# Softmax sums divided out at the accumulator, one head at a time, and the high half of the attention output cast on ScalarE

### What does this kernel compute?

```python
xn = _layernorm(x)
qkv = xn @ W_pack                       # 16 q heads, 8 k heads, 8 v heads of 128
q, k = rope(q), conv2(rope(k));  v = conv2(v)
scores = einsum("bqhd,bkhd->bhqk", q, k) / sqrt(128)
mask = (j <= i) & (i - j < 128)
probs = softmax(where(mask, scores, min))
attn = einsum("bhqk,bkhd->bqhd", probs, v).reshape(b, s, 16 * 128) @ W_o
h1 = silu(einsum("th,ehi->eti", xn, w1)); h2 = silu(einsum("eti,eij->etj", h1, w2))
ffn = einsum("eth,te->th", einsum("etj,ejh->eth", h2, w3), gates)   # top 4 of 8 experts
return x + attn + ffn
```

### What does the change do?

GpSimd no longer multiplies the probabilities by the reciprocals of their sums; the transposes wait for the exponentials instead. The product with W_o is kept apart for the two heads, in two halves of its PSUM bank, with the same number of matmuls, and VectorE adds each half to the accumulator with a multiply by that head's reciprocal. The second of the two adds stands behind the cut of the low half. The cast of the attention output's high half moves from the head of VectorE's step to the head of ScalarE's, and the reciprocals get one slot for each tile.

```diff
--- before.py
+++ after.py
@@ -173,7 +173,7 @@
         st = sb("st", [P, 4, GROUP * P])
         low = sb("low", [P, 4, 2])
         total = sb("total", [P, 4, 2])
-        recip = sb("recip", [P, 4, 2])
+        recip = sb("recip", [P, TILES, 2])
         pt = sb("pt", [P, HALF])
         pt_hi = sb("pt_hi", [P, HALF], F32R)
         pt_lo = sb("pt_lo", [P, HALF], F32R)
@@ -246,7 +246,7 @@
 
         s_mm, before_copied, joined = sem("s_mm"), sem("before_copied"), sem("joined")
         low_done, exp_done, taps_scaled = sem("low_done"), sem("exp_done"), sem("taps_scaled")
-        recip_done, norm_done = sem("recip_done"), sem("norm_done")
+        recip_done, half_added = sem("recip_done"), sem("half_added")
         pt_mm, unfolded, pthi_done, ptlo_done = sem("pt_mm"), sem("unfolded"), sem("pthi_done"), sem("ptlo_done")
         o_mm, ohi_done, olo_done = sem("o_mm"), sem("ohi_done"), sem("olo_done")
         wo_mm, acc_done = sem("wo_mm"), sem("acc_done")
@@ -545,7 +545,7 @@
 
             def transpose_probs(g, i, u):
 
-                wait(pe, norm_done, u + 1)
+                wait(pe, exp_done, u + 1)
                 wait(pe, unfolded, units_before(g, i, u))
                 if drained(g, i):
                     wait(pe, y_done, UNITS - 2)
@@ -580,11 +580,11 @@
                 wait(pe, wolo_done, g + 1)
                 wait(pe, olo_done, u + 1)
                 wait(pe, acc_done, u)
-                terms = [(a, b, h) for h in range(GROUP)
-                         for a, b in ((ot_hi, wo_hi), (ot_hi, wo_lo), (ot_lo, wo_hi))]
-                for n, (a, b, h) in enumerate(terms):
-                    last = nc.tensor.matmul(wo_ps[:, 0:HIDDEN], a[:, i % 2, h * P:(h + 1) * P], b[:, h, :],
-                                            start=n == 0, stop=n == len(terms) - 1)
+                terms = ((ot_hi, wo_hi), (ot_hi, wo_lo), (ot_lo, wo_hi))
+                for h in range(GROUP):
+                    for n, (a, b) in enumerate(terms):
+                        last = nc.tensor.matmul(wo_ps[:, h * HIDDEN:(h + 1) * HIDDEN], a[:, i % 2, h * P:(h + 1) * P],
+                                                b[:, h, :], start=n == 0, stop=n == len(terms) - 1)
                 last.then_inc(wo_mm, 1)
 
             def hidden(unit):
@@ -804,6 +804,11 @@
                                                 accum_out=total[:, i % 4, h:h + 1])
                 last.then_inc(exp_done, 1)
 
+            def high_out(i, u):
+                wait(act, o_mm, u + 1)
+                wait(act, wo_mm, u - 1)
+                nc.scalar.copy(ot_hi[:, i % 2, :], o_ps[:, 0:GROUP * P]).then_inc(ohi_done, 1)
+
             def high_probs(g, i, u):
                 wait(act, unfolded, u + 1)
                 wait(act, o_mm, units_before(g, i, u))
@@ -844,6 +849,9 @@
                 units = [piece if piece and piece[0] == "h" else None for piece in pieces]
                 kg, kp = issued_before(g, i, 2)
                 keys = part_exists(kg) and PARTS[kp][0] == K_SLOT
+                _, i1, u1 = unit_at(g, i, -2)
+                if unit_exists(u1):
+                    high_out(i1, u1)
                 if keys:
                     key_tap_waits(kg, kp)
                 pg, p = issued_before(g, i, 1)
@@ -1009,11 +1017,6 @@
                                                      lmax[:, :].unsqueeze(2).to_broadcast([P, TILES, EXPERTS]),
                                                      ALU.mult, ALU.mult))
 
-            def high_out(i, u):
-                wait(dve, o_mm, u + 1)
-                wait(dve, wo_mm, u - 1)
-                nc.vector.tensor_copy(ot_hi[:, i % 2, :], o_ps[:, 0:GROUP * P]).then_inc(ohi_done, 1)
-
             def low_out(i, u):
                 wait(dve, ohi_done, u + 1)
                 nc.vector.tensor_tensor(ot_lo[:, i % 2, :], o_ps[:, 0:GROUP * P], ot_hi[:, i % 2, :].bitcast(F32),
@@ -1024,7 +1027,15 @@
                 wait(dve, wo_mm, u + 1)
                 wait(dve, acc_done, u)
                 wait(dve, y_done, tiles_before(g, i))
-                nc.vector.tensor_tensor(acc[:, j, :], acc[:, j, :], wo_ps[:, 0:HIDDEN], ALU.add).then_inc(acc_done, 1)
+                wait(dve, recip_done, u + 1)
+                nc.vector.scalar_tensor_tensor(acc[:, j, :], wo_ps[:, 0:HIDDEN], recip[:, j, 0:1], acc[:, j, :],
+                                               ALU.mult, ALU.add).then_inc(half_added, 1)
+
+            def add_other_head(j, u):
+
+                wait(dve, half_added, u + 1)
+                nc.vector.scalar_tensor_tensor(acc[:, j, :], wo_ps[:, HIDDEN:2 * HIDDEN], recip[:, j, 1:2], acc[:, j, :],
+                                               ALU.mult, ALU.add).then_inc(acc_done, 1)
 
             def join(g, i, u):
 
@@ -1061,7 +1072,8 @@
 
             def reciprocals(i, u):
                 wait(dve, exp_done, u + 1)
-                nc.vector.reciprocal(recip[:, i % 4, :], total[:, i % 4, :]).then_inc(recip_done, 1)
+                wait(dve, acc_done, u - TILES + 1)
+                nc.vector.reciprocal(recip[:, i, :], total[:, i % 4, :]).then_inc(recip_done, 1)
 
             def turn(g, p):
 
@@ -1147,13 +1159,13 @@
                         add_gated(g, i, *pieces[n][1:])
 
                 _, i1, u1 = unit_at(g, i, -2)
-                if unit_exists(u1):
-                    high_out(i1, u1)
                 _, i3, u3 = unit_at(g, i, -3)
                 if unit_exists(u3):
                     add_out(g, i, i3, u3)
                 if unit_exists(u1):
                     low_out(i1, u1)
+                if unit_exists(u3):
+                    add_other_head(i3, u3)
                 pg, p = issued_before(g, i, 1)
                 rotated = part_exists(pg) and PARTS[p][0] != V_SLOT
                 if rotated:
@@ -1251,12 +1263,6 @@
                                                   ALU.subtract)
                 ins.then_inc(lo_done, 1)
 
-            def normalise(i, u):
-                wait(pool, recip_done, u + 1)
-                s = st[:, i % 4, :].rearrange("p (h c) -> p h c", h=GROUP)
-                r = recip[:, i % 4, :].unsqueeze(2).to_broadcast([P, GROUP, P])
-                nc.gpsimd.tensor_tensor(s, s, r, ALU.mult).then_inc(norm_done, 1)
-
             def low_probs(g, i, u):
                 wait(pool, pthi_done, u + 1)
                 cols = key_cols(i)
@@ -1283,12 +1289,7 @@
                 for refill in refills(g, i):
                     low_weights(*refill)
                 even = [unit for unit in hidden_units(g, i) if unit[4] % 2 == 0]
-                for unit in even[:1]:
-                    low_unit(unit)
-                _, i2, u2 = unit_at(g, i, 2)
-                if unit_exists(u2):
-                    normalise(i2, u2)
-                for unit in even[1:]:
+                for unit in even:
                     low_unit(unit)
 
             steps(pool, step)
```

### What did one profiled run look like?

One profiled execution on the slowest core, in us unless ns is written; L12 is line 12 of the kernel. 1 busy time (PEld: TensorE's weight loads), 2 busy tenths in 40 slices (PEclk: granted clock), 3 DMA queues, 4 the chain that ended last, 5 costly groups with the idle time before them and its releaser, 6 DMA issues.

```text
span 649.9 us, 11207 instructions
## 1 busy us (share of the span) xinstructions
PE 623.6 (96%) x3704; PEld 549.0 (84%) x3704; DVE 484.6 (75%) x906; ACT 421.2 (65%) x956; POOL 478.3 (74%) x396
## 2 busy tenths in 40 slices
PE   6899999999999999999999999999999999999986
PEld 6577888898989888898988989889888988889875
DVE  6668587886887768786778868877787867787665
ACT  4856786666767667666766667676666667666631
POOL 3585879777896868868697778968788686975642
PEclk9999999999999999999999999999999999999989
DMA  7320101002010111101111020100211000000001
GB/s 259 138 97 1 58 26 66 33 1 66 18 66 32 34 49 66 33 2 50 33 66 33 2 66 17 66 33 5 79 52 46 1 2 18 1 0 2 1 1 66
DMA packets 23192, 27.31 MB, mean 42 GB/s; under 512 B 1888, under 2 KB 16736, under 8 KB 23136
## 3 DMA queue, kind: packets, MB, share of 16 engines
q1 hardware_dynamic: 23136, 26.60, 12.1%
HBM read 25.55 MB, written 1.05 MB: 41 GB/s over the span
## 4 chain that ended last, share of the span: by engine, by line
PE 79%; DVE 8%; issue 5%; ACT 4%; POOL 1%; DMA 1%; SPq 0%; POOLq 0%; DVEq 0%; ACTq 0%
PE part_ps L519 12%; PE h_ps L615 12%; PE h_ps L617 11%; PE h_ps L616 11%; PE y_ps L642 6%; PE wo_ps L586 6%; PE h_ps L642 6%; PE o_ps L573 6%; PE s_ps L534 2%; PE s_ps L533 2%; PE s_ps L532 2%; PE pt_ps L559 2%; DVE unit_sb L1118 1%; DVE rot L1059 1%; DVE acc L1136 1%
## 5 line engine op out<-in xcount | busy, mean ns | idle before, releaser
L1118 DVE SCALAR_TENSOR_TENSOR unit_sb<-unit_sb,h_ps 128x512 f32<-128x512 f32 x128 | 87.6, 684 | 98.6 <-ACT unit_sb L833 98.6
L1272 POOL TENSOR_TENSOR h_lo<-unit_sb,h_hi 128x512 fp32r<-128x512 f32 x64 | 90.9, 1420 | 45.0 <-ACT h_hi L840 45.0
L840 ACT CAST h_hi<-unit_sb 128x512 fp32r<-128x512 f32 x128 | 79.7, 622 | 55.9 <-DVE unit_sb L1118 54.4
L615 PE MATMUL h_ps<-h_hi,w_hi 128*128 128x512 f32 x256 | 101.2, 396 | 2.5 <-POOL w_lo L1224 2.5
L1264 POOL TENSOR_TENSOR pt_lo<-pt,pt_hi 128x512 fp32r<-128x512 f32 (+1 forms) x62 | 79.7, 1285 | 30.2 <-ACT pt_hi L812 30.2
L803 ACT ACTIVATE st<-st,low 128x128 f32<-128x128 f32 x128 | 50.4, 396 | 78.4 <-DVE low L1049 78.4
L616 PE MATMUL h_ps<-h_lo,w_hi 128*128 128x512 f32 x256 | 100.2, 391 | 0.0
L617 PE MATMUL h_ps<-h_hi,w_lo 128*128 128x512 f32 x256 | 100.1, 391 | 0.0
L833 ACT ACTIVATE unit_sb<-h_ps 128x512 f32<-128x512 f32 x128 | 76.1, 595 | 36.5 <-PE h_ps L617 34.9
L1224 POOL TENSOR_TENSOR w_lo<-w_raw,w_hi 128x512 fp32r<-128x512 f32 x64 | 92.5, 1460 | 1.4 <-ACT w_hi L722 0.9
L1239 POOL TENSOR_TENSOR rot_sin<-swapped,sin_sb 128x512 f32<-128x512 f32 x48 | 62.7, 1307 | 39.5 <-ACT swapped L769 39.5
(11 more groups left out here) (157 smaller groups left out, 1909.0 us busy)
## 6 DMA issues: line engine op xcount, KB each, us to landing
w_raw<-in_L_ffn_w SPq DMA_DIRECT2D x16, 512.0 KB, 3.3
w_raw<-in_L_ffn_w SPq DMA_DIRECT2D x8, 1024.0 KB, 4.9
wa_raw<-in_L_attn_W_pack SPq DMA_DIRECT2D x16, 128.0 KB, 2.4
wa_raw<-in_L_attn_W_pack SPq DMA_DIRECT2D x8, 256.0 KB, 2.6
wo_raw<-in_L_attn_W_o SPq DMA_DIRECT2D x8, 256.0 KB, 2.6
acc<-in_L_attn_hidden SPq DMA_DIRECT2D x4, 256.0 KB, 3.4
out<-acc SPq DMA_DIRECT2D x8, 128.0 KB, 1.8
cos_sb<-in_cos SPq DMA_DIRECT2D x1, 512.0 KB, 5.6
```

The source lines that it names most:

```text
L615: nc.tensor.matmul(o, w_hi[:, k, cols], x_hi[:, k, toks], start=k == 0, stop=False)
L840: nc.scalar.copy(halves_of(layer)[0][:, c, :], unit_sb[:, c % 2, :]).then_inc(hhi_done, 1)
L1118: nc.vector.scalar_tensor_tensor(unit_sb[:, c % 2, :], unit_sb[:, c % 2, :], 1.0, h_ps[c % 2][:, :], ALU.add, ALU.mult).then_inc(silu_done, 1)
L1272: nc.gpsimd.tensor_tensor(lo[:, c, :], unit_sb[:, c % 2, :], hi[:, c, :].bitcast(F32), ALU.subtract).then_inc(hlo_done[0], 1)
```

### How long did it take before?

| | before |
|---|---|
| time, median of 3 (us) | 653.35 (652.69 to 654.77) |
| the profiled execution's own time (us) | 652.58 |
| its span in the trace (us) | 649.9 |
| TensorE busy | 623.6 us, 96% |
| VectorE busy | 484.6 us, 75% |
| GpSimd busy | 478.3 us, 74% |
| ScalarE busy | 421.2 us, 65% |
| mean granted TensorE clock | 0.997 |

### What was expected?

The prediction took TensorE, busy in 96% of the span, to set the time. It summed 653.35 + 1 (groups) + 0.5 (end), rounded down a little to 654.5 us, with a range from 649.0 to 658.5 us.

### What happened to the run time?

Change in run time: +0.64%.

With the change the kernel took 657.47 us (median of 11 runs, 655.38 to 660.0); the kernel before took 653.59 us in the runs beside it (median of 11). The ratio is 1.0064, with a 95% interval from 1.0047 to 1.008: slower by 0.64%, some 4.2 us (3.1 to 5.2 us). The granted clock is not the cause: at a mean granted TensorE clock of 0.991 or 0.992, four runs with the change took 657.47 to 657.87 us, and six of the kernel before (beside the experiments) 653.04 to 654.30 us. The profiled execution has a span of 654.2 us. GpSimd's busy time fell from 478.3 to 433.8 us and VectorE's from 484.6 to 476.2 us; ScalarE's rose from 421.2 to 442.0 us. TensorE's stayed about the same, 623.6 and 621.0 us.

What follows compares the result with a forecast made beforehand.

Steps and rivals of the forecast that it cites:

- the projection's wait for the rotary product: TensorE's largest wait that can move: for VectorE's rotary product, 7.1 us in 9 waits, about one in each group.
- ScalarE's term: The cast, first in ScalarE's step, moves the chain through the copy and VectorE's mask join: up to 0.3 us a group.
- VectorE's term: Ahead of the rotary product, two adds of 473 ns replace a cast and an add: 0.12 us more in each step.
- GpSimd's relief: Instructions no longer running beside GpSimd's multiply get shorter: about 0.25 us less a group, a guess.
- The sum: Some 0.1 to 0.2 us in each of 8 groups, +1 us, and +0.5 us at the end of the kernel.
- At the end: Nothing hides the adds: last unit's second add about 0.5 us, tail steps 0.1 each, less the multiply's gain; +0.5 in all.
- the three chances: For the whole kernel: faster by over 0.3% 0.29, within 0.3% 0.36, slower by over 0.3% 0.35.
- The strongest way to the other side: GpSimd's relief speeds VectorE's step, removing most of the projection's 7.1 us waits: about 648.5 us; faster by over 0.3%: 0.29.

### Why was the prediction right in its direction and too small?

**The main cause.** The change made the kernel 0.64% slower because the cast at the head of ScalarE's step delays what ScalarE does after it, in the two steps ahead of the one place in a group where TensorE waits for VectorE's rotary product. In each of the two steps it costs 0.27 us, and the delay is passed on through GpSimd's rotary multiply and through ScalarE's copy for the mask join, for which VectorE had been waiting already. TensorE's wait grew from 0.84 to 1.57 us in a group. With the cast put back on VectorE in just these two steps of eight, the wait was 1.05 us, a group of steps took 76.26 us (76.29 before the change, 76.78 with it), and the kernel 653.46 us (ratio to the kernel before 1.0014, from 0.999 to 1.0037). With one more cast at the head of ScalarE's steps in the kernel before and nothing else changed, the wait was 1.55 us and the kernel 1.0% slower.

**Where it acts: right.** The prediction named the projection's wait for the rotary product, about one in each group and 7.1 us in all, as what could grow, by way of ScalarE's copy and VectorE's mask join. It grew to 11.8 us, and the join's idle time before that copy stayed at 0.64 us, where it had been 0.65: VectorE took over ScalarE's delay in full.

**ScalarE's term: too small.** The prediction took up to 0.3 us a group. It looked at the step that ends in the wait alone; the chain begins a step earlier, and the delay is 0.53 us.

**VectorE's term: right.** It took 0.12 us for two adds of 473 ns in place of a cast and an add. In the last step, the only one where VectorE's own list sets the chain, it was about 0.13 us. In the two steps before, VectorE's list did not matter: with the cast and both adds there, 0.45 us more than before the change, the rotary multiply and the mask copy kept their places.

**GpSimd's relief: wrong.** The prediction took off about 0.25 us, called a guess, for instructions that no longer run beside GpSimd's multiply. In the step that ends in the wait, the VectorE instruction that had run beside it, the convolution, took 1.59 us before and 1.60 after: GpSimd had its weights to split beside it, and then the rotary multiply. What did come back, about 0.24 us a group, came on TensorE, mostly in the W_o matmuls (302 and 281 ns before, 298 and 277 after). It is not that the multiply no longer ran beside them: in the kernel before, six of them took 0.71 us in one and the same step whether it ran beside them or not, and 0.68 us with the change. So the two separate sums are left as the likely reason, though no run has them alone.

**The sum.** Seven groups at 0.49 us are 3.4 us, where the prediction had 1; from the first to the last wait of the projection the trace has 3.55 us more (535.97 and 539.52 us). At the end it had 0.5 us; TensorE's waits there grew by 1.2 us, from 5.6 to 6.8. Of this 0.5 us is the last product's, which waited 0.9 us for the low half before and 1.4 us for the second add with the change. That is some 4.7 us, against 4.2 us measured (3.1 to 5.2). The length of the end can't confirm its part: from the last wait of the projection on, the profiled executions took 86.2 us before and 85.8 with the change, but TensorE's granted clock from 600 to 640 us was 0.95 to 0.96 in the one and 1.00 in the other. The time of 657.47 us lies in the range that was given, and the forecast of 654.5 us was 3 us too low. That it lies there is in part luck: the range was 9.5 us wide, the three chances were nearly even (0.29, 0.36, 0.35), and the likeliest was a change within 0.3%. The strongest way to the other side, that GpSimd's relief would take most of the projection's waits away, did not occur: 46 us of multiplies less on GpSimd shortened neither the projection's waits nor those at the end.

The Trainium skill, page "SBUF — State Buffer", section "Summary: rules for kernel authors", says that when VectorE has two SBUF inputs while a GpSimd operation reads SBUF, the second one to issue fully blocks until the first finishes. The trace agrees: in the same step of the kernel before, of the change, and of the change with the cast back on VectorE in the two steps, VectorE's subtraction for the low half started at three different times behind GpSimd's instruction and took 1.55, 1.69 and 1.11 us, and each time it ended 0.58 to 0.61 us after GpSimd's next one had begun.

### What carries over to other kernels?

The share of busy time of an engine doesn't say where in its list a new instruction is free: ScalarE was busy 65% of the span, and 0.37 us at the head of its step still reached TensorE. Before moving work to a less busy engine, follow the chain back from TensorE's wait over more than one step, and note at each step whose idle time ends on whom; an engine that idles for another one there has the room, and that other one has none. A cast that costs 0.37 us in two steps of eight can be left where it was in those two.

### What did the runs show of the hardware?

VectorE's 128x512 subtraction with two operands in SBUF, started while GpSimd was busy, ended 0.58 to 0.61 us after GpSimd's next instruction had begun, whatever its own start: it took from 1.11 to 1.69 us in the places shown, and 0.68 us with GpSimd idle. So a longer list ahead of it was free here, and a later GpSimd was not. And the 256-column W_o matmuls took about 4 ns less each where each head had its own sum and GpSimd's multiply was gone, also in steps in which that multiply had not run beside them.
